# Layer weights packed and loaded layer by layer, and their conversion moved within the block

### What is the reference?

```python
# attention stack, LAYERS = 6, D = 128, FF = 512, x: (4, 1024, 128)
for l in range(N_LAYER):
    q, k, v = proj(Wq[l], bq[l]), proj(Wk[l], bk[l]), proj(Wv[l], bv[l])
    Qp, Kp = favor_phi(q, omega[l]), favor_phi(k, omega[l])     # exp(+-u - |x|^2/2)
    a = causal_linear_attention(Qp, Kp, v)                      # chunks of 128
    a = einsum('bsd,de->bse', a, Wo[l]) + bo[l]
    h1 = layer_norm(out + a, g1[l], be1[l])
    y = relu(einsum('bsd,df->bsf', h1, W1[l]) + bf1[l])
    y = einsum('bsf,fd->bsd', y, W2[l]) + bf2[l]
    out = layer_norm(h1 + y, g2[l], be2[l])
# around it
x = x + layernorm(attention_stack(layernorm(x)))
h = layernorm(x)
for blk in range(3):
    y = gelu(layernorm(qlora_linear(h, 2 * blk)) * gamma + beta)
    h = qlora_linear(y, 2 * blk + 1) + h
x = x + layernorm(h)
```

### What was edited?

The host packs the inputs: one array per layer for the four attention weights, one for the two feed-forward weights, one for the layer's eight rows, one for all tables by feature; x and the output are laid out by partition. The first layer's parts are loaded at the start, from the queues of SyncE and ScalarE; SyncE issues a later layer's three loads one by one as blocks of the layer before have added their state. ScalarE converts the weights before phi_q instead of after it (the first layer's W1 one iteration later), GpSimd takes the low half one iteration later. The table transposed by feature now has the biases of q and k too, comes one place earlier and is copied by VectorE. GpSimd makes the first block's low half of x ahead of the causal masks.

```diff
+ROWS = ("bv", "bv", "bo", "g1", "be1", "bf2", "g2", "be2")
+EARLY_ROWS = 3
...
-        WQK = sb("w_qk", [128, LAYERS, 2 * D])
+        WA = sb("w_attn", [128, LAYERS, 4 * D])
...
-        WF = sb("w_1", [128, LAYERS, FF])
+        WFD = sb("w_ffn", [128, LAYERS, 2, FF])
...
+        LROWS = sb("layer_rows", [128, LAYERS, len(ROWS), D])
...
+        qk_in = [sem(f"w_attn_in_{l}") for l in range(LAYERS)]
+        vo_in = [sem("w_vo_in_first")] + qk_in[1:]
+        ffn_in = [sem(f"w_ffn_in_{l}") for l in range(LAYERS)]
+        rows_in = [sem(f"rows_in_{l}") for l in range(LAYERS)]
+        bvo_in = [sem("bv_bo_rows_in_first")] + rows_in[1:]
...
                 def tokens(p):
-                    sp.dma_start(XI[0:HALF, p], quarters[p, :, 0::3]).then_inc(x_in[p], 16)
-                    sp.dma_start(XI[HALF:CH, p], quarters[p, :, 1:3]).then_inc(x_in[p], 16)
-
-                def weights(dst, src, arrived, l):
-
-                    layers = slice(0, 1) if l == 0 else slice(1, LAYERS)
-                    sp.dma_start(dst[:, layers], src[layers].rearrange("l d e -> d l e")).then_inc(arrived[l], 16)
-
-                def second_weights(l):
-                    layers = slice(0, 1) if l == 0 else slice(1, LAYERS)
-                    for f in range(FT):
-                        sp.dma_start(WD[:, layers, f, :], W2[layers, 128 * f:128 * f + 128, :]
-                                     .rearrange("l f d -> f l d")).then_inc(wd_in[l], 16)
-
-                def row(dst, src, arrived, l):
-
-                    layers = slice(0, 1) if l == 0 else slice(1, LAYERS)
-                    sp.dma_start(dst[:, layers], src[layers].partition_broadcast(128)).then_inc(arrived, 16)
+                    sp.dma_start(XI[:, p], x[p]).then_inc(x_in[p], 16)
+
+                def after_state(t):
+
+                    sp.wait_ge(state_0, t + 1)
 
                 tokens(0)
-                weights(WQK[:, :, 0:D], Wq, wqk_in, 0)
-                weights(WQK[:, :, D:2 * D], Wk, wqk_in, 0)
-                for n, src in enumerate((bq, bk)):
-                    sp.dma_start(BQKR[LAYERS * n:LAYERS * n + LAYERS, :], src).then_inc(bqk_in, 16)
+                sp.dma_start(WA[:, 0, 0:2 * D], w_attn[0, :, 0:2 * D]).then_inc(qk_in[0], 16)
                 tokens(1)
-                weights(WV, Wv, wv_in, 0)
-                for s in range(CPT):
-                    row(BV[:, :, s], bv, bv_in[0], 0)
                 for p in range(2, NBLK):
                     tokens(p)
-                for table, src in (("g1", g1), ("be1", be1), ("g2", g2), ("be2", be2),
-                                   ("bf1", bf1.rearrange("l (t f) -> (l t) f", t=FT)), ("ln_g", ln_g), ("ln_b", ln_b),
-                                   ("qb", qbias)):
-                    at = COLUMNS[table]
-                    sp.dma_start(TABLES[at:at + src.shape[0], :], src).then_inc(tables_in, 16)
-                row(BO, bo, bo_in, 0)
-                weights(WO, Wo, wo_in, 0)
-                weights(WF, W1, wf_in, 0)
-                for table, src in ((G1, g1), (BE1, be1), (BF2, bf2)):
-                    row(table, src, rows_in[0], 0)
-                second_weights(0)
-                for table, src in ((G2, g2), (BE2, be2)):
-                    row(table, src, rows_in[0], 0)
-                for table, src in ((BO, bo), (G1, g1), (BE1, be1), (BF2, bf2), (G2, g2), (BE2, be2)):
-                    row(table, src, rows_in[1], 1)
-                for s in range(CPT):
-                    row(BV[:, :, s], bv, bv_in[1], 1)
-                weights(WQK[:, :, 0:D], Wq, wqk_in, 1)
-                weights(WQK[:, :, D:2 * D], Wk, wqk_in, 1)
-                weights(WV, Wv, wv_in, 1)
-                weights(WO, Wo, wo_in, 1)
-                weights(WF, W1, wf_in, 1)
-                second_weights(1)
-                sp.dma_start(QI[:, :, :], qw.rearrange("w o d -> o w d")).then_inc(q_in, 16)
-                sp.dma_start(QSC[:, :, :], qscale.rearrange("w o g -> o w g")).then_inc(q_in, 16)
-                sp.dma_start(LA[:, :, :], lora_a.rearrange("w r d -> r w d")).then_inc(q_in, 16)
-                sp.dma_start(LB[:, :, :], lora_b.rearrange("w o r -> o w r")).then_inc(q_in, 16)
-                sp.dma_start(QB[:, :, :], qbias.unsqueeze(0)).then_inc(qb_in, 16)
+                sp.dma_start(LROWS[:, 0, EARLY_ROWS:], layer_rows[0, EARLY_ROWS:].partition_broadcast(128)) \
+                    .then_inc(rows_in[0], 16)
+                sp.dma_start(WFD[:, 0], w_ffn[0]).then_inc(ffn_in[0], 16)
+                for l in range(1, LAYERS):
+                    after_state(max(NBLK * l - 5, 0))
+                    sp.dma_start(WA[:, l], w_attn[l]).then_inc(qk_in[l], 16)
+                    after_state(NBLK * l - 4)
+                    sp.dma_start(WFD[:, l], w_ffn[l]).then_inc(ffn_in[l], 16)
+                    after_state(NBLK * l - 3)
+                    sp.dma_start(LROWS[:, l], layer_rows[l].partition_broadcast(128)).then_inc(rows_in[l], 16)
+                after_state(TASKS - 5)
+                sp.dma_start(QI[:, :, :], q_int).then_inc(q_in, 16)
+                sp.dma_start(QSB[:, :], q_scales_b).then_inc(q_in, 16)
+                sp.dma_start(LA[:, :, :], lora_a).then_inc(q_in, 16)
+                sp.dma_start(QB[:, :, :], q_bias).then_inc(qb_in, 16)
                 for p in range(OWN):
                     sp.wait_ge(n_out, NORM["h", p] + 1)
-                    sp.dma_start(out_quarters[p, :, 0::3], XK[0:HALF, OWN + p]).then_inc(stored, 16)
-                    sp.dma_start(out_quarters[p, :, 1:3], XK[HALF:CH, OWN + p]).then_inc(stored, 16)
-                sp.wait_ge(stored, 2 * 16 * OWN)
+                    sp.dma_start(out[p], XK[:, OWN + p]).then_inc(stored, 16)
+                sp.wait_ge(stored, 16 * OWN)
...
                     if it == -1:
                         logit_tables()
+                        feature_tables()
...
-                act.dma_start(OMR[:, :, :], omega.rearrange("l d m -> d l m")).then_inc(om_in, 16)
+                act.dma_start(OMR[:, :, :], omega).then_inc(om_in, 16)
+                act.dma_start(TABLES[:, :], tables).then_inc(tables_in, 16)
+                act.dma_start(WA[:, 0, 2 * D:], w_attn[0, :, 2 * D:]).then_inc(vo_in[0], 16)
+                act.dma_start(LROWS[:, 0, 0:EARLY_ROWS], layer_rows[0, 0:EARLY_ROWS].partition_broadcast(128)) \
+                    .then_inc(bvo_in[0], 16)
                 act.dma_start(GATE[:, :], gate).then_inc(gate_in, 16)
...
+                    l = it // NBLK + 1
+                    if it == 1:
+                        weights_1(0)
+                    if it > 0 and l < LAYERS:
+                        if it % NBLK == 1:
+                            weights_qk(l)
+                        if it % NBLK == 2:
+                            weights_1(l)
                     if full_task(it + 1):
                         phi_q(it + 1)
-                    if it == -1:
-                        feature_tables()
-                    if it == 0:
-                        weights_1(0)
-                    l = (it + 1) // NBLK + 1
-                    if it >= 0 and l < LAYERS:
-                        if (it + 1) % NBLK == 2:
-                            weights_qk(l)
-                        if (it + 1) % NBLK == 3:
-                            weights_1(l)
...
-                def scaled_biases():
-                    dve.wait_ge(bqk_full, 1)
-                    nc.vector.tensor_scalar(BQK[:, :], bias_bank(), S_X, None, ALU.mult).then_inc(bias_done, 1)
+                def feature_tables():
+                    dve.wait_ge(tables_t, 1)
+                    nc.vector.tensor_scalar(BQK[:, :], tables_bank()[:, COLUMNS["bq"]:], S_X, None, ALU.mult) \
+                        .then_inc(bias_done, 1)
+                    nc.vector.tensor_copy(COL[:, :], tables_bank()).then_inc(col_ready, 1)
 
...
                     if it - 3 in INPUTS:
                         if it > -1:
                             rstd(NORM["in", it + 1])
-                        x_lo(it - 3)
+                            x_lo(it - 3)
                         input_tokens(it + 1)
                     if full_task(it - 3) and feeds(it - 3):
                         layer_rstd_2(it - 3)
                     if full_task(it - 2):
                         h1_tokens(it - 2)
                     l = (it + 1) // NBLK
-                    if it == 0:
+                    if it == 1:
                         weights_1_lo(0)
                         h1_table(0)
                     elif it > 0 and (it + 1) % NBLK == 0 and l < LAYERS:
                         h1_table(l)
                     if it >= 0 and it % NBLK == 2 and it // NBLK + 1 < LAYERS:
                         x_table(it // NBLK)
-                    if it >= 0 and l + 1 < LAYERS:
-                        if (it + 1) % NBLK == 2:
-                            weights_qk_lo(l + 1)
-                        if (it + 1) % NBLK == 3:
-                            weights_1_lo(l + 1)
```

(131 more changed lines are left out.)

4 lines of the change are left out of this document (removed).

### What did one profiled run look like?

The page is one execution under the profiler, slowest core; times in us unless marked ns, Lnnn a source line. Parts: engine busy times, 40 slices in busy tenths (PEclk is TensorE's granted clock), DMA queues, the critical chain, the costliest instruction groups (busy, mean ns, idle before and its releaser), DMA issues.

```text
span 407.3 us, 15505 instructions; the slowest of 8 cores (397.5 to 407.3 us)
## 1 busy us (share of the span) xinstructions
PE 347.8 (85%) x6420; PEld 290.4 (71%) x6420; DVE 276.3 (68%) x764; ACT 217.2 (53%) x464; POOL 157.9 (39%) x237
## 2 busy tenths in 40 slices
PE   5785679999998999889998989998897758889992
PEld 4463567888786888778877878787686645768971
DVE  5254455788786798768887878888685386363474
ACT  2432435676666667765866657666545644430131
POOL 4123141553455344634552464345434420231231
PEclk9558778899998999998999989999899998886697
DMA  2588860000000000000000000000000000000001
GB/s 64 115 162 151 245 162 2 2 3 4 3 2 3 4 3 2 3 3 3 3 2 4 4 2 3 3 4 2 4 2 2 2 2 3 2 0 2 0 2 26
DMA packets 15217, 10.29 MB, mean 25 GB/s; under 512 B 2597, under 2 KB 13613, under 8 KB 15150
## 3 DMA queue, kind: packets, MB, share of 16 engines
q1 hardware_dynamic: 14950, 9.31, 10.4%
q10 hardware_dynamic: 200, 0.00, 0.0%
HBM read 9.04 MB, written 0.26 MB: 23 GB/s over the span
## 4 chain that ended last, share of the span: by engine, by line
PE 64%; DVE 14%; issue 8%; POOL 8%; ACT 3%; DMA 1%; SPq 0%; ACTq 0%; DVEq 0%; POOLq 0%
PE banks L668 10%; PE banks L656 9%; PE banks L504 8%; PE banks L599 7%; PE banks L614 6%; PE banks L607 5%; PE banks L580 4%; DVE x_normed_cur L1248 4%; PE banks L533 3%; DVE h_normed L1237 3%; POOL ln_rstd L1506 3%; PE banks L623 3%; PE banks L568 2%; POOL w_lo L1497 2%; DVE ln_stats L1225 1%
## 5 line engine op out<-in xcount | busy, mean ns | idle before, releaser
L1192 DVE TENSOR_TENSOR scores_masked<-banks,causal 128x1024 f32<-128x1024 f32 x88 | 103.5, 1218 | 21.3 <-PE banks L504 20.9
L504 PE MATMUL banks<-phi_q_by_parity,phi_k 32*64 32x256 f32 (+1 forms) x1408 | 46.3, 370 | 7.6 <-issue 6.2
L533 PE MATMUL banks<-scores_masked,v_padded 128*32 128x128 f32 x1408 | 46.7, 287 | 1.0 <-issue 1.0
L668 PE MATMUL banks<-w,ff_feat 128*128 128x128 f32 x352 | 44.6, 282 | 0.0
L1006 ACT ACTIVATE ff_feat<-banks,tables_by_feature 128x256 f32<-128x256 f32 x88 | 36.8, 473 | 14.3 <-PE banks L656 13.1
L504 PEld LDWEIGHTS banks<-phi_q_by_parity,phi_k 32*64 32x64 f32 x1408 | 29.7, 144 | 19.9 <-issue 11.8
L668 PEld LDWEIGHTS banks<-w,ff_feat 128*128 128x128 f32 x352 | 42.7, 198 | 0.1
L533 PEld LDWEIGHTS banks<-scores_masked,v_padded 128*32 128x32 f32 x1408 | 40.4, 115 | 1.8 <-issue 1.3
L1502 POOL TENSOR_TENSOR ln_rstd<-ln_var_eps,minus_half 128x2 f32<-128x2 f32 x22 | 15.5, 703 | 66.9 <-DVE ln_var_eps L1219 66.9
L930 ACT ACTIVATE lines_squares<-banks,b_qk 128x256 f32<-128x256 f32 x92 | 36.2, 475 | 9.4 <-PE banks L580 9.3
L947 ACT ACTIVATE phi_q<-banks 128x512 f32<-128x512 f32 x22 | 13.1, 597 | 45.8 <-PE banks L599 45.8
(11 more groups left out here) (158 smaller groups left out, 799.0 us busy)
## 6 DMA issues: line engine op xcount, KB each, us to landing
w<-L_attn_W SPq DMA_DIRECT2D x1, 1280.0 KB, 10.6
w<-L_attn_W SPq DMA_DIRECT2D x4, 320.0 KB, 9.2
g_rows<-L_attn_g SPq DMA_DIRECT2D x2, 320.0 KB, 9.0
be_rows<-L_attn_be SPq DMA_DIRECT2D x2, 320.0 KB, 10.5
bv_rows<-L_attn_bv SPq DMA_DIRECT2D x2, 320.0 KB, 16.1
x_in_tok<-x SPq DMA_DIRECT2D x8, 64.0 KB, 3.0
q_int<-L_ffn_qweights SPq DMA_DIRECT2D x1, 384.0 KB, 4.9
bo_rows<-L_attn_bo SPq DMA_DIRECT2D x1, 320.0 KB, 7.0
```

Of the source, the lines that this page charges most:

```text
L504: return nc.tensor.matmul(P[where, g, CH * at:CH * at + CH * (halves.stop - halves.start)], k, q.rearrange("p h a i -> p (h a i)"), start= ...
L533: ins = nc.tensor.matmul(attn_bank(f)[to:to + 32, CH * s:CH * s + CH], VP[:, buf, s, 8 * f + 2 * g + par, :], SM[:, f, g, 1 - s, :, par, : ...
L668: ins = nc.tensor.matmul(chunks("W2", t)[:, s, :], Y[:, t % 2, f, CH * s:CH * s + CH], WD[:, l, f, :], start=(f == 0), stop=(f == FT - 1))
L1192: nc.vector.tensor_tensor(SM[:, f, 2 * pair:2 * pair + 2].rearrange("p g s h a i -> p g s (h a i)"), by_chunk_, MASK[:, :, :, :, :].rearra ...
```

### What were the times without the change?

| what | value |
|---|---|
| time, median of 3 runs | 407.51 us (405.35 to 408.55) |
| the profiled execution | 409.05 us |
| its span, slowest core (core 6) | 407.3 us; the others 397.5 to 405.6 us |
| busy on that core: PE, DVE, ACT, POOL | 347.8, 276.3, 217.2, 157.9 us |
| share of the chain that ended last: PE, DVE, issue, POOL | 64%, 14%, 8%, 8% |
| DMA: packets, bytes, share of packets under 2 KB | 15217, 10.29 MB, 13613 of 15217 |
| granted TensorE clock, mean of core 6 | 0.896 |

### What was predicted before the run?

TensorE was taken to bound steady work, 12.40 us busy of a 12.58 us block. 407.5 - 16 (conversions) - 12 (opening) - 1 (low half ahead of the masks) = 378.5 us, range 367 to 391 us.

### What happened to the run time?

The edit saved 7.1% of the run time.

The changed kernel takes 378.13 us (median of 4 runs, 376.80 to 379.27) against 406.77 us before (four runs; the table ahead has three of them): a ratio of 0.9293, 95% interval 0.9239 to 0.9346, so 28.6 us are gone (26.6 to 31.0 by the interval of the ratio). The profiled execution took 379.27 us, its slowest core, core 4, has a span of 377.5 us, the others 367.4 to 376.5 us.

The account below looks back on a forecast made before the run.

Parts of the forecast that it names:

- 16 us for the conversions: Steady part, four layers after the opening: moving the weight conversions ends longer blocks, 17.4 us counted, 16 us taken.
- 13 us for the opening: Opening: 12 us from loading only the first layer there, plus 1 us for the low half ahead of the masks.
- four layers at 4.35 us each: Layers after the opening: each weight conversion costs about 1.20 + 3.15 = 4.35 us over four plain blocks, 17.4 us.
- the second long block: In every layer, the longer of two long blocks: 15.73 us against 12.58 us for a plain one.
- the 2.1 us in which it waits for logits: ScalarE's wait for the logits in a block, where the change puts its weight copy.
- only the first layer: Opening: with only the first layer's weights loaded there, most waits go; 12 us taken for the opening.
- 8.6 us of issue time: Opening, two blocks from logits to logits: 8.6 of 40.5 us are issue time while queues carry all layers' loads.
- the piece of 5.64 us: Opening, part of the issue time: TensorE's wait ahead of the second half of the second task's scores.
- The other 2.96 us: Opening, rest of the issue time: TensorE's wait at the first product with W1, counted as the loads' doing.
- 16 queues with loads: Opening: the forecast said 16 queues still carry all layers' loads during the 8.6 us of issue time.
- The low half ahead of the masks: Opening, GpSimd: making the first low half of x before the causal masks gains 1 us.
- The way to slower: Paced loads land late: GpSimd waits 9 us in each of five layers, 423 us; little weight, slower 0.03.

### Why was the prediction right, and where its terms were not?

The forecast was 378.5 us and the kernel took 378.13 us. The larger cause was named rightly. Of the two large terms, 16 us for the conversions and 13 us for the opening, one was too small and one too large, and they cancelled: the cause was foreseen, but that the sum came within 0.4 us is luck.

**The main cause: GpSimd no longer waits for ScalarE's weight copy ahead of the reciprocal root of the layer norm.** Before, ScalarE copied the next layer's weights only behind the exponential of the query logits, GpSimd then made the low half, 1.28 us for W1, and the root on which TensorE's next products depend queued behind it, in two blocks of every layer. With the conversions alone put back into the changed kernel it took 399.7 us instead of 378.1; with them alone moved in the kernel before, 389.7 instead of 406.6. So they are worth 17 to 21.6 us of the 28.6. The chain of waits shows it too: the subtraction of 1.28 us and the root behind it stand in it in the long blocks, with the conversions back as before, and are gone from it in the changed kernel, where every such block takes 12.55 us. The forecast took 16 us, from four layers at 4.35 us each.

**What that term was made of was not what the forecast said.** It priced each layer by the slowest core of the profile, where the second long block took 15.73 us at 0.89 of TensorE's clock. On six of eight cores that block took 14.6 us at a full clock, and a layer paid 1.25 + 2.05 = 3.3 us. The forecast also left out the fifth conversion, the one at the end of the opening. By the trace the steady part is 5 x 2.05 + 4 x 1.25 = 15.3 us on those six cores and 5 x 3.15 + 4 x 1.25 = 20.8 us on core 6, where the clock fell in all five (19.7 us on core 3, where it fell in four). The two measured values, 17 and 21.6 us, lie near these sums; that the clock is what sets them apart is not shown. In the traces of those two sorts of core the instructions are the same; what differs is that on the slower ones the granted clock fell in the block in which TensorE had stood for the late root. On core 6, for one, TensorE stood from 125 to 126.7 us, and the clock was at 1.00 up to 128 us, at 0.50 (1.2 GHz) from 129 to 131 us, and at 1.00 again from 132 us. In the changed kernel the blocks in the same place stand at 1.00.

**One move would have done.** The forecast put the gain down to both: ScalarE's copy into the 2.1 us in which it waits for logits, and GpSimd's subtraction a block later. ScalarE's move alone gave 377.3 us, GpSimd's alone 377.9, both as fast as the two together within the spread. With the copy early, the 1.27 us of the low half end 0.6 us before the variance for the root arrives; with the subtraction late, nothing waits for the copy, and of the 0.4 and 0.6 us by which it delays the exponentials all but 0.1 us of a block is covered. Both together buy room, not time.

**The opening was over-priced, and its reason was half wrong.** The forecast gave it 13 us, the masks' order included, because only the first layer is loaded there. With the conversions back where they were the rest of the change was worth 6.0 us (5.2 to 6.9). In the traces the first product with W2, the second of the feed-forward's weights, starts 9.4 us earlier (median of the cores, 61.0 to 51.6 us; with the conversions back it is at 53.2 us). The step that failed is "only the first layer": with every load issued at the start, but packed, the kernel took 378.7 us, no different within the spread. So the packed loads suffice, all at once or paced.

What it is in them is mostly open. When the later layers' loads were cut into pieces of 512 B, with the same bytes, order and number of loads, the loads still held 0.95 of the DMA engines from 30 to 40 us (0.34 with large ones, on the same core), TensorE stood 1.0 to 2.9 us on every core, and the first product with W2 started 3.6 us later (54.3 against 50.7 us); in time this was 381.1 us against 378.7, which by itself is within the spread. So of the 10.3 us between 61.0 and 50.7 us the size of these packets is worth about a third at most, though there were then as many packets as before (15,274 and 15,217). The other 6.7 us belong to what both of these runs share and the kernel before lacks: the first layer's own packed loads and their place in the order, fewer loads, the packed tables and the layout of x. No run takes these apart.

The Trainium skill, "Runtime: NRT & Kernel Launch", section "Instruction fetch mechanics", says that a sequencer streams its code in blocks of 16 KiB through a DMA queue of its own and that the cost is mostly hidden. The trace agrees on the size (52 packets, 0.85 MB), and in the steady part of the changed kernel one wait of that kind shows, 0.62 us on one core. In the opening of the kernel before, with the engines full of loads, waits of 2.2 to 6.2 us stood where the code came late; if they are the code's, which is not measured by itself, it was not hidden there. The Trainium skill, "DMA: Bandwidth & Descriptors", section "Why small descriptors are slow (HBM only)", names a fixed cost per packet and per descriptor; that the same bytes in pieces of 512 B kept the engines busy longer agrees with it.

**Three readings in the opening were wrong.** The forecast counted 8.6 us of issue time, in which the profile names nothing that TensorE waits for, as the loads' doing. Of these only the piece of 5.64 us went. The other 2.96 us are in both kernels, on all cores: there the first product with W1 waits for GpSimd, as the timeline of the changed kernel shows, core 4.

```profile
45.34 0.73 POOL L1464 TENSOR_TENSOR x_tok<-x_normed,layer_rows 128x256 f32<-128x256 f32 x1
46.03 0.72 POOL L1482 TENSOR_TENSOR h_feat_lo<-h_feat,h_feat_hi 128x256 fp32r<-128x256 f32 x1
46.85 0.55 PE L611 MATMUL banks<-h_feat_hi,w_hi 128*128 128x256 f32 x1 [2.96 <-issue]
```

The product starts 0.1 us after the low half of its input is done, whatever the label says. And on core 3 of the kernel before the opening was held up by something else: ScalarE stood 6.8 us for the one load that brings the Wk of five layers, and TensorE behind it (a wait without a shown reason of 1.3 us stands there too, off the chain). With a load for each layer that wait is gone too, also when all are issued at the start. Nor were there 16 queues with loads: in the trace these loads go through one queue, q1, on 16 DMA engines.

**The small terms.** The low half ahead of the masks gave 0.9 us of first logits (forecast 1 us). The way to slower, paced loads that land late, did not come about: in the changed kernel a layer's row tables landed in 3.9 us (median), and from 53 to 300 us no engine waited for a load on the profiled core.

What stays open, beside the parts of the opening: the sum doesn't come out exactly. The conversions alone gave 17 us (14 to 20) and the rest alone 6.0 us (5.2 to 6.9), 23 together against 28.6 (26.6 to 31.0); the upper ends add up to 27, and no run was made to settle it. In the two profiled executions, slowest core against slowest, the first product with W2 starts 10.9 us earlier (64.6 to 53.7 us), the 18 blocks from there on take 19.8 us less (245.8 to 226.0 us), and the rest 0.9 us more, together 29.8 us; in this one pair the opening is nearer to the 13 us forecast.

### What carries over to other kernels?

A conversion that one engine makes for another should stand where the second engine isn't yet due for a step on the critical path; look for the wait that ends just before a short, late step (here a root of 0.7 us behind a subtraction of 1.3 us), and price it by the blocks of all cores, not by one. Of two moves that loosen the same wait either may be enough, so test each alone. For loads at the start, pack first: packed, all layers' loads were all but done by 35 us here, where before they filled the DMA engines beyond 50 us, and the waits that pace them added nothing.

### What did the runs show of the hardware that I had not expected?

TensorE seems to stand for its own code: in the kernel before on seven of eight cores, 2.2 to 6.2 us at one place of the opening, with a label that names no engine. Where all loads were packed and the DMA engines free by 35 us the wait was gone on seven of eight cores. With small packets TensorE stood up to 2.9 us in the midst of 64 products that no semaphore parts. And one late dependence of 2.05 us cost 3.15 us on two cores of eight, where the mean granted clock of that block was 0.89; on the others it stayed at 1.00, with the same instructions.
